# Routing inside the attention stage, token rows scattered by expert, rows loaded contiguously

**Profiler page.** The page is one execution under the profiler, slowest core; times in us unless marked ns, Lnnn a source line. Parts: engine busy times, 40 slices in busy tenths (PEclk is TensorE's granted clock), DMA queues, the critical chain, the costliest instruction groups (busy, mean ns, idle before and its releaser), DMA issues.

```text
span 606.5 us, 9787 instructions
## 1 busy us (share of the span) xinstructions
PE 441.4 (73%) x2700; PEld 351.4 (58%) x2700; DVE 343.4 (57%) x1076; ACT 267.9 (44%) x651; POOL 328.0 (54%) x405
## 2 busy tenths in 40 slices
PE   0557888988997658789947788788787887999200
PEld 0225546655664634589625777677776876899100
DVE  5486999999878416989112333433433433455273
ACT  1454787786775333300101233333333333455374
POOL 4435897798657322500570165565665656544394
PEclk9975999999998897965886799998999899999655
DMA  4492000000000000030110144444444444453552
GB/s 135 113 373 81 2 17 18 2 18 19 1 18 19 11 8 18 0 131 0 35 54 0 57 176 144 178 166 165 166 156 160 171 157 170 171 213 133 165 194 75
DMA packets 33628, 58.97 MB, mean 97 GB/s; under 512 B 5821, under 2 KB 15549, under 8 KB 33577
## 3 DMA queue, kind: packets, MB, share of 16 engines
q1 hardware_dynamic: 28776, 48.51, 22.2%
q0 software_dynamic: 4800, 9.84, 5.5%
HBM read 19.72 MB, written 9.11 MB: 48 GB/s over the span
## 4 chain that ended last, share of the span: by engine, by line
PE 34%; DVE 11%; another core or an unknown queue 8%; issue 3%; DMA 2%; POOL 1%; ACT 1%; SPq 0%; DVEq 0%; ACTq 0%; POOLq 0%
PE bank L1321 16%; PE bank L1339 9%; PE bank L1294 3%; PE bank L1271 2%; DVE tile_val L1044 2%; DMA xnT_all<-routed_rows 2%; DVE actT L1113 2%; PE bank L1285 1%; DVE oh_lane L1043 1%; DVE yo L1119 1%; PE bank L1313 1%; PE bank L1260 1%; ACT ash L1224 1%; POOL frs L613 1%
## 5 line engine op out<-in xcount | busy, mean ns | idle before, releaser
L1321 PE MATMUL bank<-xT,w 128*128 128x128 f32 x900 | 127.8, 289 | 8.9 <-issue 5.6
L1321 PEld LDWEIGHTS bank<-xT,w 128*128 128x128 f32 x900 | 112.3, 197 | 15.3 <-issue 10.0
L933 POOL DMA_INDIRECT routed_rows<-yo,row_out x75 | 73.7, 983 | 82.9 <-DVE yo L1119 71.6
L1113 DVE SCALAR_TENSOR_TENSOR actT<-bank,tile_bias,gl 128x128 f32<-128x128 f32 x225 | 69.1, 347 | 80.2 <-PE bank L1321 58.7
L928 POOL DMA_INDIRECT x_all<-token_table,row_in x75 | 72.3, 965 | 77.6 <-DVE row_in L1083 32.2
L1205 ACT ACTIVATE gl<-bank,tile_bias 128x128 f32<-128x128 f32 x225 | 68.2, 365 | 74.0 <-PE bank L1321 46.7
L1339 PE MATMUL bank<-we_sb,actT 128*128 x450 | 66.2, 284 | 26.1 <-DVE yo L1119 25.2
L1339 PEld LDWEIGHTS bank<-we_sb,actT 128*128 128x128 f32 x450 | 57.1, 194 | 32.5 <-issue 32.5
L1199 ACT ACTIVATE xT<-bank 128x128 f32<-128x128 f32 x75 | 21.0, 280 | 71.4 <-remote 48.2
L1119 DVE COPY yo<-bank 128x128 f32<-128x128 f32 x75 | 21.8, 291 | 53.9 <-remote 25.8
L1271 PE MATMUL bank<-xnT_all,ws_sb 128*128 128x512 f32 x64 | 34.8, 688 | 12.6 <-DVE ash L1091 11.6
(11 more groups left out here) (186 smaller groups left out, 908.2 us busy)
## 6 DMA issues: line engine op xcount, KB each, us to landing
w<-we_sb SPq DMA_DIRECT2D x75, 384.0 KB
we_sb<-we SPq DMA_DIRECT2D x1, 4608.0 KB
x_all<-x SPq DMA_DIRECT2D x8, 256.0 KB, 2.8
token_table<-x_all SPq DMA_DIRECT2D x8, 256.0 KB, 2.0
x_all<-routed_rows SPq DMA_DIRECT2D x8, 256.0 KB, 4.6
xnT_all<-routed_rows SPq DMA_DIRECT2D x8, 256.0 KB, 5.0
out<-ash SPq DMA_DIRECT2D x8, 256.0 KB, 2.3
x_all<-token_table,row_in POOLq DMA_INDIRECT x75
```

Source lines behind the costliest of these rows:

```text
L933: ng.indirect_dma_start(routed, bass.IndirectOffsetOnAxis(ap=row_out[:, n:n + 1], axis=0), yo[n % YO][:, :], None).then_inc(scattered[n % ...
L1113: nv.scalar_tensor_tensor(actT[n % UA][:, at], ps_a[j][:, 0:P], tile_bias[:, j, n:n + 1], gl[n % 2][:, at], ALU.add, ALU.mult).then_inc(s2 ...
L1321: return nt.matmul(to[:, 0:P], w1[m][:, off:off + P], xT[m][:, :], start=True, stop=True)
```

**Old kernel.**

| what | before |
|---|---|
| median of 3 runs (lowest, highest) | 610.79 us (608.97, 611.94) |
| the profiled execution: time, span | 608.19 us, 606.5 us |
| mean granted TensorE clock | 0.886 |
| busy: PE, DVE, ACT, POOL | 441.4, 343.4, 267.9, 328.0 us |
| attention half, to the last logits | 0 to 231 us |
| shared MLP and routing, to the first expert matmul | 231 to 341.6 us |
| expert tiles, 75 | 341.6 to 563 us |
| last stage | 563 to 606.5 us |

**Task.**

```python
x = layernorm(x + attn(x))            # ln0, ln1, time shift, k/v/r, wkv scan over time, Wo, ln2, channel mix
xf = x.reshape(-1, 128)
ys = geglu(xf @ Ws1 + bs1) @ Ws2 + bs2                 # shared, hidden 256
logits = (xf @ Wr + br) / 1.5
top_val, top_idx = top_k(logits, 2); top_w = softmax(top_val)
yE = geglu(xf @ We1[e] + be1[e]) @ We2[e] + be2[e]     # hidden 384, wanted for the two chosen experts only
out = layernorm(x + ys + sum over the two of top_w * yE)
```

**Patch.** The ranking and placing of tokens is done in four batches of two chunks (`chosen`, `placed`), three of them in turns 10, 12 and 14 of the attention pipeline, the last in the second block. Each expert has a region in DRAM, so a slot is known without the totals. GpSimd scatters every token row twice, with its code, weights and number appended (136 columns), 33 of the 64 scatters in the attention half and 31 at the head of the second block. SyncE then reads each tile's 128 rows in one contiguous load (`load_rows`); the one-hot map and the gathers are gone. VectorE works out where results go from the appended columns (`where_to`), and multiplies the tile's result by the token's weight while it copies it out of PSUM. The attention pipeline is spread over 9 stages instead of 5, with a new order in each turn; two squares per chunk and the difference `d2` leave GpSimd, and ScalarE takes the squares and a second affine copy of h2. The shared MLP runs in one piece, its product on VectorE, its sum on GpSimd. The diff, cut to its core:

```diff
-    UX = 4 * U
-    YO = 3 * U
-    assert TILES % U == 0 and TILES % YO == 0
+    XB, YO = 2 * U, 2 * U
+    assert TILES % U == 0
+    RW = C + 8
+    CODE, SECOND, DW, TOKEN, W0 = range(C, C + 5)
+    REGION = N + P
+    UNUSED = TILES - SLOTS // P
+    PADS = E + UNUSED
+    EX = E + 1
     EPS, NEG, TAU = 1e-5, -1e38, 1.5
-    JB = 8
-    NJ = K * NT
-    NQ = NJ // JB
+    BATCH = ((0, 2), (2, 4), (4, 6), (6, 8))
+    BT = 2 * CT
...
-    table = nc.dram_tensor("token_table", (N, C), F32, kind="Internal").ap()
+    dispatch = nc.dram_tensor("dispatched_rows", (E * REGION + UNUSED * P, RW), F32, kind="Internal").ap()
...
-            with sp.Fori(0, CH) as c:
-                sp.wait_ge(s["xn_ready"], c + 1)
-                sp.dma_start(table_v[:, ds(c, 1), :, :].rearrange("p n t c -> p (n t) c"), x_all[:, ds(c * CT, CT), :]).then_inc(s["table_written"], 16)
-
-        DEPTH = 4
+        DEPTH = 8
+        SENT = 33
...
+        def chosen(v, b):
+
+            nv = nc.vector
+            lo, hi = BATCH[b][0] * CT, BATCH[b][1] * CT
+            m = hi - lo
+
...
+            for k, of in enumerate((lg[:, lo:hi, :], lg2[:, 0:m, :])):
...
+                routed_by(nv.tensor_reduce(top[k][:, 0:m], of, AX.X, ALU.max))
+                routed_by(nv.tensor_tensor(eq[:, 0:m, :], of, over(top[k][:, 0:m], E), ALU.is_equal))
+                routed_by(nv.tensor_tensor(eq[:, 0:m, :], eq[:, 0:m, :], under(keep_first[:, :], m), ALU.mult))
+                routed_by(nv.tensor_reduce(found, eq[:, 0:m, :], AX.X, ALU.max))
+                routed_by(nv.tensor_tensor(pick[k][:, 0:m, :], under(keep_first[:, :], m), over(found, E), ALU.is_equal))
+                if k == 0:
+                    routed_by(nv.scalar_tensor_tensor(lg2[:, 0:m, :], pick[0][:, 0:m, :], -1e30, of, ALU.mult, ALU.add))
+            nv.tensor_tensor(fall[:, 0:m], top[1][:, 0:m], top[0][:, 0:m], ALU.subtract).then_inc(s["fall_ready"], 1)
+            nv.tensor_tensor(sel[:, 0:m, :], pick[0][:, 0:m, :], pick[1][:, 0:m, :], ALU.add).then_inc(s["chosen"], 1)
...
+        def placed(v, b, ps):
...
+            v.wait_ge(s["rel_ready"], b + 1)
+            routed_by(nv.tensor_scalar(total[:, 0:m], rel[:, 0:m], 1.0, None, ALU.add))
+            routed_by(nv.reciprocal(rows_all[:, lo:hi, W0], total[:, 0:m]))
+            routed_by(nv.tensor_tensor(w_second[:, 0:m], rel[:, 0:m], rows_all[:, lo:hi, W0], ALU.mult))
+            nv.tensor_tensor(rows_all[:, lo:hi, DW], w_second[:, 0:m], rows_all[:, lo:hi, W0], ALU.subtract)
+            v.wait_ge(s["prefix_ready"], b + 1)
+            routed_by(nv.tensor_tensor(eq[:, 0:m, :], ps[:, 0:m * E].rearrange("p (n e) -> p n e", e=E), under(run[:, :], m), ALU.add))
+            nv.tensor_tensor(run[:, :], run[:, :], ps[:, m * E:(m + 1) * E], ALU.add)
+            for k in range(K):
+                last = nv.tensor_tensor(pick[k][:, 0:m, :], pick[k][:, 0:m, :], eq[:, 0:m, :], ALU.mult)
+            routed_by(last)
+            for k in range(K):
+                last = nv.tensor_reduce(slot[:, k, 0:m], pick[k][:, 0:m, :], AX.X, ALU.add)
+            routed_by(last)
...
+            def add(to, w, of, n, stop=False, first=False):
+                return nt.matmul(ps[:, to * E:(to + n) * E], w[:, :], sel[:, of:of + n, :].rearrange("p n e -> p (n e)"),
+                                 start=first, stop=stop)
+
+            add(0, upper, 0, m + 1, first=True)
+            for d in range(1, m + 1):
+                last = add(d, ones_bf, 0, m + 1 - d, d == m)
+            last.then_inc(s["prefix_ready"], 1)
...
+        def scatter_rows(g, first, last):
+
+            ng = nc.gpsimd
+            for i in range(first, last):
+                n, k = i // K, i % K
+                for b, (lo, hi) in enumerate(BATCH):
+                    if n == lo * CT and k == 0:
+                        g.wait_ge(s["slots_ready"], b + 1)
+                ng.indirect_dma_start(dispatch, bass.IndirectOffsetOnAxis(ap=slot_i[:, k, n:n + 1], axis=0), rows_all[:, n, :],
...
+                if i == 14:
+                    chosen(v, 2)
+                if i == 10:
+                    chosen(v, 0)
+                at(3, stats1)
...
+                if i == 10:
+                    placed(v, 0, pT[:, PT_PREFIX])
...
-            def square(c, j):
-                g.wait_ge(s["relu_done"], c * HF + j + 1)
-                ng.tensor_tensor(kf[:, j, :], kf[:, j, :], kf[:, j, :], ALU.mult).then_inc(s["sq_pool"], 1)
...
+                if i == 11:
+                    scatter_rows(g, 9, 12)
+                if i == 12:
+                    scatter_rows(g, 16, 18)
+                if i == 13:
+                    scatter_rows(g, 25, 27)
+                if i == 14:
+                    scatter_rows(g, 31, 32)
+                at(2, deviation, "1")
+                at(5, deviation, "2")
...
+            sp.wait_ge(s2["rows_known"], 1)
+            for n in range(E):
+                to = sp.value_load(pad_at[0:1, n:n + 1], min_val=0, max_val=E * REGION - P)
+                sp.dma_start(dispatch[ds(to, P), :], pad_rows[n * P:(n + 1) * P, :]).then_inc(s2["pads_placed"], 16)
+            sp.wait_ge(s2["tiles_known"], 1)
+            sp.wait_ge(s["dispatched"], SLOTS // P * 16)
+            sp.wait_ge(s2["pads_placed"], E * 16)
+
+            def load_rows(n):
+                at = sp.value_load(word[0:1, n:n + 1])
+                row = sp.snap((at >> 4) * P).with_bounds(min_val=0, max_val=E * REGION + (UNUSED - 1) * P)
+                if n >= XB:
+                    sp.wait_ge(s2["goes_ready"], (n - XB) // U + 1)
+                    sp.wait_ge(s2["xT_psum"], n - XB + 1)
+                sp.dma_start(xg[n % XB], dispatch[ds(row, P), :]).then_inc(x_loaded2[n % XB], 16)
+
+            def load_weights(n):
+                at = sp.value_load(word[0:1, n:n + 1])
+                e = sp.snap(at & 15).with_bounds(min_val=0, max_val=E - 1)
+                if n >= U:
+                    sp.wait_ge(s2["up_ready"], (n - U + 1) * HK)
+                sp.dma_start(w1[n % U][:, :], we1_sb[:, ds(e, 1), :].rearrange("p a h -> p (a h)")).then_inc(w1_loaded[n % U], 16)
+
+            for n in range(U):
+                load_rows(n)
+            for n in range(TILES):
+                load_weights(n)
+                if n + U < TILES:
+                    load_rows(n + U)
...
-            def gather(n):
-                if n < UX:
-                    g.wait_ge(s2["rows_ready"], 1)
-                    g.wait_ge(s["table_written"], CH * 16)
-                else:
-                    g.wait_ge(s2["xT_psum"], n - UX + 1)
-                ng.indirect_dma_start(xg[n % UX][:, :], None, table,
-                                      bass.IndirectOffsetOnAxis(ap=row_in[:, n:n + 1], axis=0)).then_inc(gathered[n % UX], 16)
...
+            scatter_rows(g, SENT, SLOTS // P)
...
+            for c in range(CH):
+                at = slice(c * CT, (c + 1) * CT)
+                g.wait_ge(s2["sh_taken"], c + 1)
+                ng.tensor_tensor(x_all[:, at, :], x_all[:, at, :], shared_out[:, at, :], ALU.add).then_inc(s2["sh_added"], 1)
...
-            def map_batch(q):
-                b = q % 2
-                after2(v, "map_used", q - 1)
-                for j in range(JB):
-                    at = q * JB + j
-                    nv.tensor_scalar(oh_lane[b][:, j, :], lane_f[:, :], lane_j[:, at:at + 1], None, ALU.is_equal)
-                    last = nv.tensor_scalar(tile_val[b][:, j, :], lane_f[:, 0:TILES + 1], tile_j[:, at:at + 1],
-                                            entry[:, at:at + 1], ALU.is_equal, ALU.mult)
-                last.then_inc(s2["tiles_ready"], 1)
...
+            chosen(v, LAST_B)
+            shared_act(0)
+            placed(v, LAST_B, ps_tot[:, PT_PREFIX])
+            find_tiles()
+            shared_act(1)
+            tell_tiles()
+            for c in range(2, CH):
+                shared_act(c)
+
+            def where_to(r):
...
+                b = r % DB
...
+                nv.tensor_tensor(other[b][:, :], rows[:, :, CODE], own_code[:, r * U:(r + 1) * U], ALU.not_equal).then_inc(s2["goes_step"], 1)
+                v.wait_ge(s2["goes_step"], steps + 1)
+                nv.tensor_tensor(moved[b][:, :, :], rows[:, :, SECOND:SECOND + 2], other[b][:, :].unsqueeze(2).to_broadcast([P, U, 2]),
+                                 ALU.mult).then_inc(s2["goes_step"], 1)
+                v.wait_ge(s2["goes_step"], steps + 2)
+                nv.tensor_tensor(goes[b][:, :, :], moved[b][:, :, :], rows[:, :, TOKEN:TOKEN + 2], ALU.add).then_inc(s2["goes_step"], 1)
+                v.wait_ge(s2["goes_step"], steps + 3)
+                nv.tensor_copy(goes_to[b][:, :], goes[b][:, :, 0]).then_inc(s2["goes_ready"], 1)
...
-                nv.tensor_copy(yo[n % YO][:, :], ps_y[:, 0:C]).then_inc(s2["yo_ready"], 1)
+                nv.tensor_scalar(yo[n % YO][:, :], ps_y[:, 0:C], goes[n // U % DB][:, n % U, 1:2], None, ALU.mult).then_inc(s2["yo_ready"], 1)
...
```

(248 more changed lines are left out.)

443 lines of the change are left out of this document (179 added, 264 removed).

**Estimate beforehand.** It took VectorE to bound the attention half, and TensorE the expert stage only with one indirect DMA per tile on GpSimd. Sum: 240 + 75 + 172 + 41 = 528, plus 1.7 outside the span: 530 us, 510 to 562 in 8 of 10.

**After the run.** Faster: a run takes 12.8% less time than it did.

The kernel after takes 531.67 us (median of 8 runs, 531.38 to 533.21) against 609.82 us (8 runs, 607.81 to 611.94): 0.872 of the time, 95% interval 0.871 to 0.874, 78 us less. The prediction was 530 us, 510 to 562.

What follows compares the result with a forecast made beforehand.

Steps and rivals of the forecast that it cites:

- Experts: Expert tiles: removing the gathers saves about 0.95 us a tile; 75 tiles at 2.26 us plus index operations, 172 against 222 us.
- Shared MLP and routing: Stage before the experts: one-hot map leaves, TensorE's own work 52 us, 31 scatters delay other engines; 110 us to 75.
- Attention half: Attention chunks: VectorE gains three routing batches of about 7 us, GpSimd 33 scatters, less slowing by GpSimd; 231 us to 240.
- Last stage: End of the kernel, after the experts: 43.5 to 41 us, as the weighing leaves ScalarE.
- The strongest way to the other side: SyncE's request per tile keeps experts at 3.2 us a tile, scatters add 41 us to attention: 640 us; slower 0.04.

**Why the prediction was right, and where its terms missed.**

The kernel fell from 609.8 to 531.7 us; 530 was predicted. The main cause is the one that carried the sum: GpSimd no longer has two indirect DMAs for each expert tile. With the gathers alone replaced by contiguous loads of fixed rows, and the old routing kept, the kernel took 536.4 us, 71 of the 78 us: the experts 165.3 us instead of 220.6, the shared stage 93 instead of 110.7, as its 20 gathers in a row were gone. With a second indirect DMA per tile given back to the new kernel, of rows that nobody reads, it took 608.8 us, and a tile 3.24 us. The rest of the change, the new routing, is needed to load rows in order at all, but in time it is worth only about 5 us so far (536.4 to 531.7): what the dropped map gives is eaten by the scatters in a row, and with these paced the kernel took 509.7 us.

*Experts: 75 tiles at the pace seen after the last gather, 2.26 us, make 172 us with the small index operations.* Right: 167.8 us at 2.25 us a tile, TensorE busy throughout. The index operations cost nothing, as TensorE is the bound. The cause lies not in the waiting for rows, which nobody read in the run with the second DMA given back. It lies not in GpSimd's own time either, as two indirect DMAs at 1.26 us are 2.52 us and GpSimd waited 22.8 of 80 us for VectorE there. With two per tile the other engines' instructions start late, VectorE's products after 3.5 us of idle time instead of 0.5.

*Shared MLP and routing: 110 us to 75.* The step that failed in size: 88.5 us. I took TensorE's own work at 52 us, which left 23 for the delay by 31 scatters in a row and the last batch of routing. Measured were 56.6 us busy and 31.9 idle. The 52 came from a row of 8.36 us for two chunks whose first matmuls ran slower; in the later chunks of the new kernel, at a granted clock of 1.00, a chunk's work takes 5.65 us, 45 us for eight. That the stage as a whole had a clock of 0.78 is part of why its busy time was more. The scatters did not only delay the engines, they stopped them: VectorE waited 31.9 us and ScalarE 36.2 us until 5 to 6 us after the last scatter, and TensorE ran one matmul in 2.5 us. With the same scatters paced by the shared MLP's matmuls the stage took 61 us and the kernel 509.7 us. The row of a VectorE that sat 15 us behind the old gathers was read, and its price per indirect DMA was set too low. Beside the first nine scatters all engines still ran; after them, each further one in the row costs its whole 1.26 us, as 33 more of them in that place showed (41 us more).

*Attention half: 231 us to 240, for routing batches and scatters.* The other step that failed, in its sign: 229 us. A batch of routing adds 4 us to a full turn (23.2 and 23.1 us against 19.2, with no scatter in it), not 7, and the 33 scatters between other GpSimd work cost 2 us in all: with all of them moved behind the attention half it ended at 227 us. Against that the new pipeline takes 19.2 us for a chunk instead of 21.9. I had priced VectorE's relief from GpSimd too low: two of its operations that no longer run beside large GpSimd operations, the mix and the output's second product, fell from 1,580 to 720 ns and from 1,410 to 692 ns, 1.6 of the 2.7 us per chunk. GpSimd is the cause: in the kernel before the product took 691 ns in the three chunks where next to no large GpSimd operation ran beside it, and in the kernel after the mix took 1,315 ns in the one chunk where two did. How the rest splits between the new order of the turns and the work moved from GpSimd to ScalarE was not tried.

*Last stage: 43.5 us to 41.* It stayed at 44 us. The weighing left ScalarE, but the end is a chain on GpSimd, an addition of 1.21 us and the deviation of about 1.7 us for each chunk, which the change left there (GpSimd busy 24.6 us of the stage before, 24.4 after).

The two larger misses, 11 us too many in the attention half and 13.5 us too few in the shared stage, cancelled. The gain of the experts was foreseen for the right reason; that the total came within 2 us was luck. The strongest way to the other side, that SyncE's row loads would slow the tiles as the gathers had, did not happen: SyncE issues two DMAs in each 2.25 us and TensorE never waits for one.

**What to carry to other kernels.**

Look at what the other engines do while one engine issues indirect DMAs close together: the loss does not show as busy time of anyone, but as "remote" and "issue" waits of engines whose inputs are done. Replace gathers by contiguous loads of the queue engine even at the price of a sorted copy in DRAM, and put the indirect DMAs that remain between other work or pace them by a semaphore; here the kernel took 22 us less with the same 31 scatters paced. A short row costs little: the first nine scatters of the row disturbed nobody, and in the paced kernel VectorE waited 3.3 us behind the first eight. Read the pace for a sum from a stretch where the disturbance is absent, if the trace has one: the 40 us after the last gather gave the expert stage to 3%.

**What the runs showed of the hardware that was not expected.**

An indirect DMA of 128 rows takes GpSimd 0.96 us, and 1.26 us with the 0.30 us to the next. From about the tenth in a row (the eighth in the paced kernel), VectorE, ScalarE and SyncE issued next to nothing (31.9 and 36.2 us of idle time; SyncE's 12 DMAs of 68 KB spread over 41.7 us, where 11 took 14.2 us with the scatters paced), and TensorE one matmul per two of them (2.5 us), or one instruction per scatter with its weight loads, also for matmuls that wait for no semaphore. After the last scatter it took 5.4 us until VectorE and ScalarE ran again. That something fills up over the first ones and drains after the last would fit this, but no run tried it. With one such DMA in 2.25 us TensorE was busy 79.9 of 80 us; with two in a tile a tile took 1 us more. Contiguous loads by SyncE do nothing of the kind: 20 of them in a row, issued within 9.7 us, left TensorE busy all the time, and VectorE and ScalarE went on behind them.

The Trainium skill, page "SBUF — State Buffer", section "Who interferes with whom", gives as its single rule that only the port pair which VectorE shares with GpSimd causes contention, and says that TensorE and ScalarE never wait on anyone. In this trace TensorE and ScalarE stood as well, ScalarE for 36.2 us, and the measurement decides: contention for that pair alone does not explain the stop. What does, the runs do not settle: whether GpSimd's preparing of the transfers, their own traffic or their completions hold up the other engines' instructions was not tried. The transfers were not filling the DMA engines, whose share was 0.16 to 0.21 in those stretches.
